# Attention context carried to the output product by transfers instead of TensorE turns, with the softmax denominators inverted in three portions

**Profile.** The page is one execution under the profiler, slowest core; times in us unless marked ns, Lnnn a source line. Parts: engine busy times, 40 slices in busy tenths (PEclk is TensorE's granted clock), DMA queues, the critical chain, the costliest instruction groups (busy, mean ns, idle before and its releaser), DMA issues.

```text
span 955.6 us, 12667 instructions
## 1 busy us (share of the span) xinstructions
PE 912.9 (96%) x4129; PEld 540.0 (57%) x4129; DVE 630.0 (66%) x1277; ACT 414.6 (43%) x789; POOL 104.7 (11%) x108
## 2 busy tenths in 40 slices
PE   8898899999999999999899999999999998999988
PEld 4747455546757545544876645554676754555445
DVE  6757898864735598883662689886473558888231
ACT  3011276772311357676221237677231135767420
POOL 5321000000321000000420100000032100000000
PEclk9999999999999999999999999999999999999999
DMA  8201698502200488812020168850220047870020
GB/s 256 62 1 23 99 111 104 90 2 88 89 1 1 94 103 116 100 35 90 7 85 1 45 96 113 104 90 3 88 89 0 1 95 99 120 89 2 2 88 22
DMA packets 45472, 64.62 MB, mean 68 GB/s; under 512 B 9910, under 2 KB 33884, under 8 KB 45148
## 3 DMA queue, kind: packets, MB, share of 16 engines
q1 hardware_dynamic: 43800, 63.22, 37.5%
q10 hardware_dynamic: 1412, 0.53, 0.2%
q0 software_dynamic: 192, 0.01, 0.0%
HBM read 25.40 MB, written 2.10 MB: 29 GB/s over the span
## 4 chain that ended last, share of the span: by engine, by line
PE 78%; DVE 10%; issue 4%; ACT 3%; SPq 2%; DMA 1%; POOL 0%; DVEq 0%; ACTq 0%
PE PS L1106 33%; PE PS L1340 12%; PE PS L1300 12%; PE PS L1316 11%; DVE neg_max L980 4%; PE PS L1416 3%; SPq L443 2%; PE PS L1397 1%; DMA KS<-k_parts 1%; PE PS L1154 1%; PE PS L1193 1%; PE PS L1196 1%; PE PS L1194 1%; DVE stats L800 1%; PE PS L1405 1%
## 5 line engine op out<-in xcount | busy, mean ns | idle before, releaser
L980 DVE TENSOR_REDUCE neg_max<-PS 128x1 f32<-128x512 f32 x512 | 322.0, 680 | 43.1 <-PE PS L1300 39.7
L733 ACT ACTIVATE PROB<-PS 128x512 f32<-128x512 f32 x512 | 270.0, 601 | 108.6 <-PE PS L1316 107.7
L1300 PE MATMUL PS<-KS,QS 96*128 96x512 f32 x384 | 172.3, 471 | 8.2 <-DMA KS<-k_parts 4.3
L1316 PE MATMUL PS<-QS,KS 98*128 98x512 f32 x384 | 149.1, 405 | 0.8 <-ACT PROB L733 0.8
L1340 PE MATMUL PS<-PROB,V 128*17 128x512 f32 x1024 | 133.9, 598 | 0.0
L1300 PEld LDWEIGHTS PS<-KS,QS 96*128 96x128 f32 x384 | 70.5, 188 | 102.9 <-DVE neg_max L980 81.3
L535 POOL TENSOR_TENSOR rstd<-var_eps,minus_half 128x2 f32<-128x2 f32 (+1 forms) x40 | 32.1, 803 | 657.6 <-DVE var_eps L810 657.6
L1316 PEld LDWEIGHTS PS<-QS,KS 98*128 98x128 f32 x384 | 72.1, 190 | 23.1 <-ACT PROB L733 13.3
L628 ACT ACTIVATE geluT<-PS 128x512 f32<-128x512 f32 x32 | 19.1, 597 | 104.8 <-PE PS L1106 104.8
L1106 PE MATMUL PS<-actT,W 128*128 128x512 f32 x128 | 57.7, 610 | 1.1 <-ACT actT L665 1.1
L1106 PE MATMUL PS<-W,hT 128*128 128x256 f32 x256 | 56.0, 380 | 0.9 <-DVE hT L923 0.9
(11 more groups left out here) (165 smaller groups left out, 1193.8 us busy)
## 6 DMA issues: line engine op xcount, KB each, us to landing
W<-in_L_xattn_w SPq DMA_DIRECT2D x8, 1024.0 KB, 7.5
QS<-q_parts SPq DMA_DIRECT2D x64, 128.0 KB, 4.6
KS<-k_parts SPq DMA_DIRECT2D x64, 128.0 KB, 4.8
QS<-q_parts SPq DMA_DIRECT2D x64, 64.0 KB, 2.3
KS<-k_parts SPq DMA_DIRECT2D x64, 64.0 KB, 2.3
QS_lent<-q_parts SPq DMA_DIRECT2D x32, 128.0 KB, 4.9
KS_lent<-k_parts SPq DMA_DIRECT2D x32, 128.0 KB, 5.0
x_in<-in_x SPq DMA_DIRECT2D x4, 512.0 KB, 3.6
```

Of the source, the lines that this page charges most:

```text
L733: act.activation(PROB[:, blk % 2, s % NJ, half, :], PS[:, SCORE_BANK + u % SCORE_BANKS, :], ACT.Exp, scale=KD ** -0.5).then_inc(exped.sem, 1)
L980: nc.vector.tensor_reduce(neg_max[:, g % 2, c:c + 1], PS[:, n % MAX_BANKS, :], AX.X, ALU.max, negate=True).then_inc(max_red.sem, 1)
L1300: pe.matmul(PS[:, n % MAX_BANKS, :], QS[slot][0:ROW_MAX, j, t * P:(t + 1) * P], KS[slot][0:ROW_MAX, j, :], start=True, stop=True).then_inc ...
L1316: pe.matmul(PS[:, SCORE_BANK + u % SCORE_BANKS, :], KS[slot][0:ROWS, j, st * P:(st + 1) * P], QS[slot][0:ROWS, j, :], start=True, stop=Tru ...
```

**Old kernel.**

| | before |
|---|---|
| time, median of 3 runs (lowest, highest) | 957.34 us (957.1, 962.38) |
| profiled execution: time, span | 957.36 us, 955.6 us |
| mean granted TensorE clock, share of full speed | 0.996 |
| busy: TensorE, its weight loads, VectorE, ScalarE, GpSimd | 912.9, 540.0, 630.0, 414.6, 104.7 us |
| chain of waits that ended last, share of TensorE, VectorE | 78%, 10% |
| turns of C, turns of CN (TensorE) | x128, x64, median 272 and 273 ns of one |
| denominators' reciprocal, product into CN (VectorE) | x32 of 250 ns, x32 of 424 ns |
| ctxT from turned CN (VectorE) | x16 of 803 ns |
| copy of C (ScalarE) | x32 of 597 ns |
| update of X12, 128x1024 (VectorE) | 1278 ns |
| longest wait of the max scores for KS by a transfer | 2.4 us (4.3 us in 4 waits) |
| issue of one small transfer by ScalarE's queue, at 429.18 us | 0.62 us |
| transfers, share of 16 engines | 37.5% |

**Task.**

```python
# M = 2 mixtures, H = 16 heads each, KD = 16 channels per head
scores = einsum('mbhtk,mbhsk->mbhts', q, kk) / sqrt(KD)
attn = softmax(scores, axis=-1)
ctx = einsum('mbhts,mbhsk->mbthk', attn, v)          # v = n1 @ mha_wv + mha_bv
mha_out = einsum('mbthk,mhkd->mbtd', ctx, mha_wo) + mha_bo[:, None, None, :]
x = x + einsum('mbtd,bm->btd', mha_out, mha_probs)   # mha_probs: softmax of the router
n2 = _ln(x, ln2_g, ln2_b)                            # and then the experts
```

**Patch.** C is no longer turned. For each round SyncE moves the 16 context rows of each of the 4 heads from C straight to their place in ctxT, and the 4 rows of denominators to DEN, 8 rows of 256 (`move_context`). VectorE inverts DEN for rounds 0 to 3 (step 57) and 4 to 6 (step 65); SyncE and ScalarE spread each inverse over the 16 rows of its head in `den_inv` (`spread`). For round 7 VectorE inverts ScalarE's copy of C as it stands, 128x512, and `spread_last` takes it from there. The order of heads in MWO and in the bias is changed to match: tiles 0 and 1 of ctxT hold rounds 0 to 3, tiles 2 and 3 rounds 4 to 7. Tiles 0 and 1 are scaled in one operation at step 64, tiles 2 and 3 after the last round. The value bias, which a softmax passes through unchanged, goes through MWO once at setup and is added to mbo_row. The output product takes tile by tile of ctxT over all tokens, the first two tiles ahead of the last two. The weights of the next element's first layer are loaded after `spread_last`. In the diff, what only concerns the order of the small setup loads is left out.

```diff
 
 NORM_STEP, TURN_STEP, PROJECT_STEP, QUERY_STEP = 53, 57, 61, 69
 GROUP_SHIFT = (0, 0, 4, 4)
+SIDE = P // 2
+ROUNDS_OF_SIDE = HT // 2
+CHUNKS = 2
+PARTS = ((0, 4, 32, 57), (4, 7, 64, 65))
+SCALE_STEP = 64
+MIX_BANK = 6
 HALF_TILES = (slice(0, 2), slice(2, 4))
 VALUE_STEP = 2
 VALUE_BANKS = (6, 7, 6, 4)
@@ -70,7 +76,7 @@
 POS_BANKS = (4, 5, 0, 1)
 FIRST_EK_BANK = 6
 SPIN_BANK, LAST_SPIN_BANK = 6, 5
-SPINS = {"start": 5, "keys": 1, "y": 1, "ln1": 3, "ff": 2, "ln2": 2, "sums": 2, "weights": 4}
+SPINS = {"start": 5, "keys": 1, "y": 1, "ln1": 3, "side": 4, "ln2": 2, "sums": 2, "weights": 4}
 QK_BANKS = (2, 3, 4, 5, 6, 7, 3, 4)
 
 
...
@@ -175,7 +181,8 @@
         rm = region(2 * P * 4)
         max_rows = at("max_rows", rm, [2 * NT * NJ, 2, P])
         sum_wide = at("sum_wide", rm, [P, ND, P])
-        denom = sb("denom", [P, NT, NJ])
+        DEN = at("DEN", rm, [P, T // CHUNKS])
+        mix_col = sb("mix_col", [P, 1])
 
 
         xs = sb("xs", [P, NT, D])
@@ -183,9 +190,11 @@
         res = sb("res", [P, NT, D])
         rn = region(NT * NJ * P * 4)
         nat = at("nat", rn, [P, NT, D])
-        CN = at("CN", rn, [P, NT, NJ * P])
-
-        X12 = sb("X12", [P, NT, D])
+        ctxT = at("ctxT", rn, [P, NJ, T])
+
+        rx = region(NT * D * 4)
+        X12 = at("X12", rx, [P, NT, D])
+        den_inv = at("den_inv", rx, [P, 2, T])
 
         ra = region(4 * NJ * T * 4)
         embT = at("embT", ra, [P, ND, T])
@@ -225,7 +234,6 @@
 
         EW1 = [at("EW1a", rv, [P, ND, F]), at("EW1b", rv + 4096, [P, ND, F])]
         EW2 = [at("EW2a", rc, [P, NF, D]), at("EW2b", rn + 4096, [P, NF, D])]
-        ctxT = at("ctxT", ra + 16384, [P, NJ, T])
 
         POS = at("POS", rb, [P, NT, T])
         EWN = at("EWN", rb + 8192, [P, NT, T])
...
@@ -335,10 +343,13 @@
         exped = count("exped", 2 * STEPS)
         pv_done = count("pv_done", 2 * HT)
         c_copied = count("c_copied", HT)
-        c_turned = count("c_turned", HT)
-        cn_made = count("cn_made", HT)
-        cn_turned = count("cn_turned", NJ)
-        ctxT_made = count("ctxT_made", NJ)
+        c_moved = [count(f"c_moved{q}", 4 * 16 * HT // 2) for q in range(2)]
+        den_moved = [count(f"den_moved{q}", 16 * len(range(q, HT - 1, 2))) for q in range(2)]
+        den_inverted = count("den_inverted", len(PARTS) + 1)
+        den_spread = [count(f"den_spread{q}", 2 * 16 * (2 * CHUNKS + 1)) for q in range(2)]
+        ctxT_made = count("ctxT_made", 3)
+        bias_mixed = sem("bias_mixed")
+        bias_added = sem("bias_added")
         mo_done = count("mo_done", 2)
         mo_added = count("mo_added", 2)
         x12_made = count("x12_made", 1)
...
 
+        def spread(eng, b, part, before, tiles):
+
+            eng.wait_ge(den_inverted.sem, den_inverted.at(b, part + 1))
+            if part:
+                eng.wait_ge(ctxT_made.sem, ctxT_made.at(b, 1))
+            elif before is not None:
+                eng.wait_ge(stored.sem, stored.at(before, 2 * 16))
+            first, last, row0, _ = PARTS[part]
+            width, per = T // CHUNKS, NJ * CHUNKS
+            for j in tiles:
+                at0 = SIDE * (j // 2) + KD * (first % ROUNDS_OF_SIDE)
+                for c in range(CHUNKS):
+                    row = row0 + CHUNKS * j + c
+                    src = DEN[row:row + per * (last - first - 1) + 1:per, :]
+                    src = src.rearrange("p (a t) -> p a t", a=1).broadcast_to((last - first, KD, width))
+                    dst = den_inv[at0:at0 + KD * (last - first), j % 2, c * width:(c + 1) * width]
+                    eng.dma_start(dst, src).then_inc(den_spread[j % 2].sem, 16)
+
+        def spread_last(eng, b, tiles):
+
+            eng.wait_ge(den_inverted.sem, den_inverted.at(b, len(PARTS) + 1))
+            for j in tiles:
+                at0 = SIDE * (j // 2) + KD * (ROUNDS_OF_SIDE - 1)
+                src = C[QUAD * j + KD:QUAD * j + KD + 1, 0, :].rearrange("p (a t) -> p a t", a=1).broadcast_to((1, KD, T))
+                eng.dma_start(den_inv[at0:at0 + KD, j % 2, :], src).then_inc(den_spread[j % 2].sem, 16)
+
         def col(name, i):
             return COLS[:, COL[name] + i:COL[name] + i + 1]
 
...
 
-            def stack_rounds(b, after):
+            def move_context(b, r):
+
+                sp.wait_ge(c_copied.sem, c_copied.at(b, r + 1))
+                side, n, q = r // ROUNDS_OF_SIDE, r % ROUNDS_OF_SIDE, r % 2
+                for first, last, row, _ in PARTS:
+                    if first <= r < last:
+                        row0 = row + NJ * CHUNKS * (r - first)
+                        sp.dma_start(DEN[row0:row0 + NJ * CHUNKS, :], C[KD:KD + QUAD * (NJ - 1) + 1:QUAD, q, :]).then_inc(den_moved[q].sem, 16)
+                for j in range(NJ):
+                    at0 = SIDE * (j // 2) + KD * n
+                    sp.dma_start(ctxT[at0:at0 + KD, 2 * side + j % 2, :], C[QUAD * j:QUAD * j + KD, q, :]).then_inc(c_moved[q].sem, 16)
+
+            def stack_rounds(b, before, after):
                 sp.wait_ge(consts_made, 1 + LENT)
                 sp.wait_ge(ff_done.sem, ff_done.at(b, 2))
                 sp.dma_start(KS_lent[ROW_MAX:ROWS, :, :].rearrange("a j (n c) -> a (j n) c", c=P).bitcast(F32),
@@ -460,6 +516,8 @@
                         if r == 2 and tiles.start > 0:
                             sp.wait_ge(max_stacked[0].sem, max_stacked[0].at(b, 16))
                         stack_tiles(r, tiles)
+                    if r >= 5:
+                        move_context(b, r - 5)
                 if after is not None:
 
                     sp.wait_ge(res2_made.sem, res2_made.at(b, 1))
...
@@ -469,7 +527,15 @@
                             sp.wait_ge(head.sem, head.at(b, head.per))
                             sp.sem_inc(wait_carrier, 1)
                     load_x(after)
-
+                for r in range(HT - 5, HT):
+                    move_context(b, r)
+                    if r == 5:
+                        spread(sp, b, 0, before, (0, 1))
+                    if r == 6:
+                        spread(sp, b, 1, before, (0, 1))
+                spread_last(sp, b, (0, 1))
+                if after is not None:
+                    sp.wait_ge(ctxT_made.sem, ctxT_made.at(b, 3))
                     sp.wait_ge(scored.sem, scored.at(b, 2 * STEPS))
                     load_mlp(after)
 
...
                                          v[m, :, :, at0 + f.start:at0 + f.stop]).then_inc(mha_loaded, 16)
                 sp.dma_start(MWV[:, :, m, :], mha_wv.rearrange("m (k p) h d -> m p k (h d)", p=P)[m, :, :, :]).then_inc(mha_loaded, 16)
-            sp.dma_start(MWO[:, :, :], mha_wo.rearrange("m h k d -> (m h k) d")
-                         .rearrange("(j p) d -> p j d", p=P)).then_inc(mha_loaded, 16)
+            wo_v = mha_wo.rearrange("m h k d -> (m h k) d").rearrange("(m j n p) d -> m n p j d", m=M, j=NJ // M, n=2)
+            for m in range(M):
+                for n in range(2):
+                    sp.dma_start(MWO[SIDE * m:SIDE * m + SIDE, 2 * n:2 * n + 2, :], wo_v[m, n, :, :, :]).then_inc(mha_loaded, 16)
...
@@ -638,13 +706,15 @@
                     act.activation(embT[:, :, h * HW:(h + 1) * HW], PS[:, h, :].rearrange("p (k t) -> p k t", k=ND),
                                    ACT.Copy).then_inc(embT_made.sem, 1)
 
-            def exp_kq(b):
+            def exp_kq(b, b_last):
 
                 for i in range(ND):
                     act.wait_ge(k_max_made.sem, k_max_made.at(b, i + 1))
                     act.activation(ekT[:, i, :], PS[:, i, :], ACT.Exp, bias=k_shift[:, i:i + 1]).then_inc(ekT_made.sem, 1)
 
                 for i in range(ND):
+                    if i == 1 and b_last is not None:
+                        spread_last(act, b_last, (2, 3))
                     act.wait_ge(q_done.sem, q_done.at(b, i + 1))
                     act.activation(q_exp[:, i, :], PS[:, 2 + i, :], ACT.Exp, bias=neg_bq[:, i:i + 1],
                                    scale=-1.0).then_inc(q_exp_made.sem, 1)
@@ -718,8 +788,12 @@
                     if i == 4 and r >= 1:
                         act.wait_ge(pv_done.sem, pv_done.at(b, 2 * r))
                         if r >= 3:
-                            act.wait_ge(c_turned.sem, c_turned.at(b, r - 2))
+                            act.wait_ge(c_moved[(r - 1) % 2].sem, c_moved[(r - 1) % 2].at(b, 4 * 16 * ((r - 3) // 2 + 1)))
+                            act.wait_ge(den_moved[(r - 1) % 2].sem, den_moved[(r - 1) % 2].at(b, 16 * ((r - 3) // 2 + 1)))
                         act.activation(C[:, (r - 1) % 2, :], PS[:, 6, :], ACT.Copy).then_inc(c_copied.sem, 1)
+                    for n, part in enumerate(PARTS):
+                        if s == part[3] + 2:
+                            spread(act, b, n, before, (2, 3))
                     if s == TURN_STEP + 1 and after is not None:
                         copy_emb(after)
                     if s < STEPS:
@@ -733,8 +807,10 @@
```

(132 more changed lines are left out.)

1 line of the change is left out of this document (removed).

**Outcome.** New time over old: 1.027, so slower.

The changed kernel takes 983.26 us (median of 4 runs, 978.98 to 989.27) against 957.78 us: 1.027 times the time before, 95% interval 1.024 to 1.031. It is slower, where 945 us and a gain of 1.3% had been forecast. The profiled execution took 982.14 us, span 980.4 us, at a mean granted TensorE clock of 0.981 (0.996 before).

What follows compares the result with a forecast made beforehand. The prediction took TensorE to bound the kernel where the change acts. It summed rounds -12, inner tails -1, last element -0.5 and setup +1 to -12.5 us, so 945 us, range 938 to 952.

Steps and rivals of the forecast that it cites:

- TensorE bounds the rounds, and the four turns of C are worth 0.43 us a round: In rounds of eight steps, VectorE's maxima and ScalarE's exponentials wait for TensorE's matmuls; removing four turns saves about 0.43 us.
- the sure part: Seven sets of four turns inside each batch element's rounds, four elements: 7 x 0.43 x 4 = 12 us saved.
- In the tail the removed turns become a wait of about 4 us for ScalarE and the transfers: Each element's tail: TensorE waits some 4 us; output product ends near 461.1 against 461.57, inner elements gain about 0.3 us each.
- The reciprocal of the whole copy of C costs 3.35 us in the chain: In the tail, VectorE's full reciprocal of C's copy takes 3.35 us, before spread, scalings and last matmuls.
- VectorE inverts the second portion too late for ScalarE's copy of C: In the tail, inversion ends at 449.7; ScalarE issues four transfers, then copies C, ending near 452.8 instead of 449.5 us.
- The last element gains 0.5 us: Both product halves end together, so VectorE's moments follow one another: perhaps 0.5 us gained in the last element.
- setup loses 1 us: Setup, with bias through the output weights and three more small loads, costs 1 us once or a little more.
- The strongest rival: Context transfers collide with stacking: 2.4 us wait for KS, three rounds, four elements, +29 us, 974 us; slower by over 1%: 0.06.

**Why the prediction was wrong.**

The main cause of the loss is the tail of each element: the spreading of the second portion of inverted denominators stands in the two issuing queues, late, in front of the last copy of C, and TensorE, which had worked through this stretch before, waits. From the end of the products with the values to the end of the output product the four elements took 49.2 us before and 69.9 after, +20.7 of the 24.8 us by which the span grew. With the eight transfers of the second portion left out these stretches sum to 51.0 us, and the kernel took 964.0 us instead of 983.3. With the same work and the same transfers, but the inversion and ScalarE's issues three steps earlier and VectorE's first scaling two, it took 970.7 us.

Point by point:

- *TensorE bounds the rounds, and the four turns of C are worth 0.43 us a round.* Right: the pair of steps that held them went from 3.49 to 3.07 us.
- *Seven rounds of four elements give 12 us, the sure part.* It held for five rounds only: 7.1 us less between the first and the sixth copy of C (8.6 by the forecast's price). Between the sixth and the seventh copy the kernel takes 6.3 us more, from there to the end of the products with the values 1.3 less, so that 2.1 us are left in all. The prediction had put ScalarE's four issues of the first portion at nothing, without a reason. In the trace no exponential starts for 2.5 us while they are issued (438.71 to 441.18 us), TensorE waits 1.00 us for one, and the products with the values around them start 5.09 us apart instead of 3.83. In every run of a changed kernel, all of which keep these issues, the stretch between the sixth and the seventh copy took 51.1 to 51.3 us, 44.8 before. No run takes them away alone, so this cause is read from the trace and not shown by a run. The same stretch is also what keeps the kernel with the second portion left out from gaining, which was still 5.8 us slower than the one before: five rounds gain 6.3 us there, and this stretch takes 6.3.
- *In the tail the removed turns become a wait of about 4 us for ScalarE and the transfers, and the inner elements gain 0.3 us each.* This is the step that failed. That a wait comes was right; its path and its size were not, and an inner element loses 5.5 to 5.9 us. The prediction's own terms already end at 461.45 us and not at the 461.1 that it gives, which leaves 0.1 us of gain. From the end of the last reciprocal to the end of the output product it counted 5.3 us (spread 2.9, scalings 1.5, last matmuls 0.9); the trace has 10.2, from 459.54 to 469.75. Four things were wrong. ScalarE's four issues take 0.77 us each, not 0.62, when SyncE issues its own four at the same time, 3.06 us in all. The last spread takes 3.67 us from the end of the reciprocal to the first scaling, not 2.9. The chain does not go over that scaling at all: the output product needs the PSUM banks of the queries, and their second exponential stands behind the last spread in ScalarE's program; it starts at 461.05 us, so that 28 of the product's 32 matmuls are still to come, 6.31 us of work at the high clock where the prediction had counted 0.9 us (it also took one tile of the product for 0.9 us; a quarter of the 7.07 us of the whole product is 1.77). And at the clock that the waits left behind these 28 took 7.96 us.
- *The clock.* The prediction had no term for it. In the second element's tail TensorE waited 2.4 us, worked 1.1 us and waited 3.4 us; the granted clock was 0.56 of full speed from 458 to 461 us and 0.50 from 462 to 464, the 1.2 GHz level, where it had been 1.00 in the whole tail before. The Trainium skill, in "TensorE: Matmul & The Clock Gate", section "What's actually happening", names two states, 1.2 GHz when idle and 2.4 GHz when busy; the trace agrees. With TensorE kept busy by products of ones in these waits, and nothing else changed, the clock was 1.00 there, the 28 matmuls took 6.31 us and the kernel 974.1 us: some 9 us of the loss come this way (9.2 by the medians, 6.5 between the two profiled executions). The low clock is a consequence of the waits, and it also reaches beyond the tail (in the last element the 16 matmuls of the first expert's hidden layer took 8.80 us, 7.11 before).
- *The reciprocal of the whole copy of C costs 3.35 us in the chain.* Right: cut to 64 columns it takes 0.55 us and the kernel took 971.9 us, 11.4 us less. The parts overlap and do not add up: they are links of one chain and share the clock's part.
- *VectorE inverts the second portion too late for ScalarE's copy of C.* Right, and it came even later than forecast: the copy came 4.26 us after the products with the values, forecast were about 3.3. Putting only ScalarE's copy ahead of its issues brought it to 0.14 us and gained nothing (984.9 us), because SyncE's queue then took 5.82 us for the four context transfers and its last spread came 5.8 us after the reciprocal. Freeing one queue only showed the other; which of the two alone would bring the whole effect was not tried.
- *The last element gains 0.5 us, setup loses 1 us.* The last element lost 3.5 us in its tail and 4.8 us behind it. Of the latter 1.2 us lie between the end of the output product and the turn of the normalized tokens (2.8 us before, 4.0 after), since both halves of the product now end together, as foreseen; the expert's weights and the clock have the rest. No loss in setup shows: the first copy of C came at 135.2 us instead of 137.2, at 135.3 to 137.3 in the experiments.
- *The strongest rival: the context's transfers collide with the stacking, 2.4 us per round.* Wrong: TensorE waited 5.2 us in all for KS, 4.3 before. The slower outcome came another way.

How a transfer is priced decided this case. With the second portion cut to a sixteenth of its bytes, in the same eight transfers per element, ScalarE's four issues of it took the same 3.06 us and the kernel 984.2 us. The Trainium skill, in "DMA: Bandwidth & Descriptors", section "Issuing engines are not separate DMA queues", says that starting transfers from several engines saves only the sequencer's time, "which is usually small relative to the DMA itself". In this trace one of ScalarE's issues takes 0.72 us in the median, about a third of the 2.1 us in which a context transfer lands; four in a row hold ScalarE for 3.06 us, longer than that landing, and it is their sum that stands in the chain.

**What to carry to other kernels.**

Price a transfer by its issue on the engine that issues it, each one, whatever its bytes, and write down what stands behind it in that engine's program: an exponential behind a wait for a far semaphore is as late as that semaphore. Where TensorE's work is replaced by a chain over other engines, ask what TensorE does meanwhile; if the answer is nothing, the work behind the wait is also paid at the lower clock. Before splitting a late step into portions, see that the portions are ready and out of the queues before the last one starts.

**What the runs showed of the hardware.**

- An issue of a transfer held ScalarE's queue for 0.72 us in the median. Four in a row beside four of SyncE's took 3.06 us, with rows of 256 columns and with rows of 16 alike, and in both cases C's copy came 4.3 us after the products with the values.
- SyncE's four context transfers of a round took 2.4 to 4.5 us to issue in the changed kernel (2.99 at the end of the second element), and 5.82 us there in the order in which ScalarE's last spreads were issued at the same time. What the queue waited for there is not shown.
- The granted clock fell to 0.50 with a single stretch of 1.1 us of work between two waits of 2.4 and 3.4 us, and was 1.00 again from 466 us on, with TensorE at work since 461.79.
